# A delta-rule scan with one state product per two heads over all sequences, its blocks in halves, its projections tile by tile

**Profiler page.** One profiled execution on the slowest core, in us unless ns is written; L12 is line 12 of the kernel. 1 busy time (PEld: TensorE's weight loads), 2 busy tenths in 40 slices (PEclk: granted clock), 3 DMA queues, 4 the chain that ended last, 5 costly groups with the idle time before them and its releaser, 6 DMA issues. The chain is left out here.

```text
span 1201.3 us, 25481 instructions
## 1 busy us (share of the span) xinstructions
PE 955.7 (80%) x10099; PEld 580.7 (48%) x10099; DVE 617.3 (51%) x2049; ACT 460.6 (38%) x1057; POOL 200.0 (17%) x374
## 2 busy tenths in 40 slices
PE   4675830366653999998999889878999998989997
PEld 2443730355442555554897345433555554854443
DVE  1544437322222777773543535510777772837665
ACT  1443520021111466664322775553366665540000
POOL 0545102110000233332000300000133332300000
PEclk9888555665555899999987999979799999989999
DMA  4043350311223033201000000000000000200000
GB/s 107 12 88 63 94 160 15 129 48 39 78 50 69 1 79 124 48 1 57 24 1 19 5 1 1 1 1 1 1 2 1 1 2 1 72 1 14 18 18 22
DMA packets 44654, 44.16 MB, mean 37 GB/s; under 512 B 9628, under 2 KB 38520, under 8 KB 43896
## 3 DMA queue, kind: packets, MB, share of 16 engines
q1 hardware_dynamic: 38952, 36.23, 11.6%
q10 hardware_dynamic: 5104, 4.74, 1.8%
q0 software_dynamic: 480, 1.57, 0.4%
HBM read 23.51 MB, written 14.81 MB: 32 GB/s over the span
## 5 line engine op out<-in xcount | busy, mean ns | idle before, releaser
L739 DVE CUSTOM_DVE_ANT_0 l_masked_scores<-psum,mask_q_rows 128x384 bf16<-128x384 f32 (+3 forms) x512 | 225.4, 488 | 74.5 <-PE psum L686 73.0
L761 ACT ACTIVATE l_probs<-psum 128x512 f32<-128x512 f32 (+1 forms) x384 | 181.4, 524 | 158.0 <-PE psum L672 156.3
L774 POOL TENSOR_SCALAR_AFFINE_SELECT l_probs<-l_probs 128x256 f32<-128x256 f32 x256 | 101.0, 407 | 424.3 <-ACT l_probs L761 424.0
L686 PE MATMUL psum<-kb_heads,q_heads 32*128 32x384 f32 (+3 forms) x512 | 112.9, 501 | 15.9 <-DVE l_neg_max_rows L728 14.3
L2006 PE MATMUL psum<-expert_w,rows_32k 128*128 128x512 f32 x256 | 116.7, 609 | 1.4 <-PEq L44 1.4
L686 PE MATMUL psum<-l_k_heads,l_q_heads 32*128 32x384 f32 (+3 forms) x512 | 114.0, 506 | 4.2 <-DVE l_neg_max_rows L728 2.7
L672 PE MATMUL psum<-l_q_and_max,l_k_heads 32*128 32x256 f32 (+3 forms) x512 | 111.9, 474 | 3.1 <-DVE l_q_and_max L745 2.9
L672 PE MATMUL psum<-l_q_and_max,kb_heads 32*128 32x256 f32 (+3 forms) x512 | 111.1, 468 | 3.0 <-DVE l_q_and_max L745 2.8
L704 PE MATMUL psum<-l_probs,rows_32k 128*32 128x512 f32 (+3 forms) x1024 | 95.9, 452 | 2.6 <-POOL l_probs L774 2.6
L672 PEld LDWEIGHTS psum<-l_q_and_max,l_k_heads 32*128 32x128 f32 x512 | 57.4, 188 | 58.5 <-ACT l_probs L761 32.9
L672 PEld LDWEIGHTS psum<-l_q_and_max,kb_heads 32*128 32x128 f32 x512 | 56.3, 185 | 58.8 <-ACT l_probs L761 33.1
(11 more groups left out here) (313 smaller groups left out, 1583.1 us busy)
## 6 DMA issues: line engine op xcount, KB each, us to landing
gram_scratch<-rows_32k SPq DMA_DIRECT2D x4, 1024.0 KB, 6.8
rows_32k<-v_new SPq DMA_DIRECT2D x128, 32.0 KB
x_rows<-in_L_attn_x_dram SPq DMA_DIRECT2D x4, 512.0 KB
heads_scratch<-rows_32k SPq DMA_DIRECT2D x2, 1024.0 KB, 5.4
heads_scratch<-q_kb_T SPq DMA_DIRECT2D x2, 1024.0 KB, 5.5
inverse_scratch<-block_inv SPq DMA_DIRECT2D x1, 2048.0 KB, 6.3
q_heads<-heads_scratch SPq DMA_DIRECT2D x2, 1024.0 KB, 6.9
ent_w<-in_L_ffn_ent_w_dram SPq DMA_DIRECT2D x2, 1024.0 KB
```

Source lines behind the costliest of these rows:

```text
L686: mm = nc.tensor.matmul(ps[:, row_bank(G, u, i), o:o + w], QT(b, gq)[r, t * P:(t + 1) * P], KT(b, gq)[r, 0:w], start=True, stop=True)
L739: last = nc.vector.tensor_tensor_reduce(out=junk[:, ROW_AT[G, u] % 2, i, o:o + w], in0=ps[:, row_bank(G, u, i), o:o + w], in1=g.maskq[:, N ...
L761: nc.scalar.activation(PT[:, G % 2, 2 * (u % 2) + i, o:o + w], ps[:, e_bank(G, u, i), 0:w], ACT.Exp, scale=SCALE).then_inc(x_ok, 1)
L774: last = nc.gpsimd.affine_select(out=d, in_=d, pattern=[[0, 2], [1, P]], compare_op=ALU.is_ge, fill=0.0, base=0, channel_multiplier=-1)
```

**Old kernel.**

| | us |
|---|---|
| time, median of 3 (1208.12 to 1224.02) | 1211.26 |
| the profiled execution's own time | 1202.99 |
| span of the profiled execution | 1201.3 |
| TensorE busy in it (granted clock 0.842 of full speed on average) | 955.7 |
| VectorE busy | 617.3 |
| ScalarE busy | 460.6 |
| GpSimd busy | 200.0 |

**Reference program.**

```python
def step(S, inp):                       # chunks of rows, 16 heads of 16
    K, V, bt = inp
    A = jnp.tril(jnp.einsum('bhik,bhjk->bhij', K, K) * bt[:, :, None, :], -1)
    rhs = V - jnp.einsum('bhck,bhkv->bhcv', K, S)
    Vn = jax.scipy.linalg.solve_triangular(eye + A, rhs, lower=True)
    S = S + jnp.einsum('bhck,bhcv->bhkv', K * bt[..., None], Vn)
    return (S, Vn)
q = (x @ Wq).reshape(b, n, H, HD)
k = _l2norm((x @ Wk).reshape(b, n, H, HD))
v = (x @ Wv).reshape(b, n, H, HD)
beta = 2.0 * jax.nn.sigmoid(x @ Wb)
q, k = _rope(q), _rope(k)
v, _state = _kernel_regression(k, v, beta)      # lax.scan of step
k = k * beta[..., None]
# causal softmax attention of q, k, v, then @ Wo
```

**Change tried.** In the scan the state product takes all 128 partitions, that is all four sequences, in one product for two heads: the moving operand v_new holds each sequence's rows in columns of their own, with zeros elsewhere. A step has 8 such products instead of 32; the 32 products for v_new stay. ScalarE evicts 512 columns with their zeros, into a part of the buffer of V and K that is read no more. GpSimd adds the two masked halves of a tile into compact rows, and these are stored (64 stores instead of 128). In the blocks, heads go in two halves x, each with its own products, store, load, inversion, and products for UW. In the projections x is loaded by quarters, and each engine's loop runs tile by tile, with the query transposes 7 and the key transposes 8 tiles behind; the last group's keys are finished on VectorE instead of GpSimd.

```diff
--- before.py
+++ after.py
...
+        QLAG, KLAG, LAST = 7, 8, NG - 1
...
-            for b in range(B):
-                sp.dma_start(g.X[R * b:R * b + R, :, :], x_d[b].rearrange("(c i) d -> i c d", i=R)).then_inc(ld_x, 16)
...
+            def load_x(q):
+                for b in range(B):
+                    sp.dma_start(g.X[R * b:R * b + R, G4 * q:G4 * q + G4, :], x_d[b, P * q:P * q + P].rearrange("(c i) d -> i c d", i=R)).then_inc(ld_x[q], 16)
...
+            load_x(0)
+            load_x(1)
...
+            load_x(2)
+            load_x(3)
...
+            for c in range(NT + KLAG):
+                q, j = c // G4, c % G4
+                if c + 1 < NT:
+                    transposed(c + 1)
...
+                if c >= KLAG:
+                    k_operands(c - KLAG)
...
+                q, j = c // G4, c % G4
+                if c < NT:
...
+                    q_operands(c - QLAG)
+                if 0 < q <= NG:
+                    if j == 0:
+                        cosines_and_sums(q - 1)
...
+                        keys(q - 1)
+                        if q == NG:
+                            key_rows(dve, nc.vector, LAST)
+                    if j == 2:
+                        queries(q - 1)
...
             def xpose(c):
+                if c % G4 == 0:
+                    pe.wait_ge(ld_x[c // G4], 16 * B)
...
-            for c in range(NT):
+            for c in range(NT + KLAG):
                 if c + 1 < NT:
                     xpose(c + 1)
-                project(c)
-                if c % G4 == G4 - 1 and c >= G4:
-                    for j in range(G4):
-                        operands((c // G4 - 1) * G4 + j)
-            for j in range(G4):
-                operands((NG - 1) * G4 + j)
+                if c < NT:
+                    project(c)
+                if QLAG <= c < NT + QLAG:
+                    q_heads(c - QLAG)
+                if KLAG <= c:
+                    k_heads(c - KLAG)
...
+        VA = g.VK[:, :, :, :].rearrange("p c h e -> p (c h e)")[:, 0:NV * 2 * N].rearrange("p (v f x q b n) -> p v f x q b n", v=NV, f=2, x=2, q=2, b=B)
+        VC = sb("v_new_and_ones", [P, 2, H, 2 * HD])
+        IS = sb("eye_and_state", [P, 2, 2, B, 2, HD])
...
+        H2 = H // 2
+        AT = g.rows32k[:, :].rearrange("p (x f c n) -> p x f c n", x=2, f=2, c=NT)
+        L = sb("block_A", [P, 2, CH, H2, CH])
+        T = sb("block_inv", [P, 2, CH, H2, CH])
+        tmp = sb("update", [P, 64 * H2])
...
+        BUF, BEFORE, ROUND = (0, 1, 0, 1, 0, 1, 2, 0), (None, None, 0, 1, 2, 3, None, 4), (1, 1, 2, 2, 3, 3, 1, 4)
...
+        def load_blocks(eng, x, hf):
+            for i in range(2):
+                eng.wait_ge(gram_st[2 * x + i], 16)
             for b in range(B):
...
+                p0 = 2 * NT * b + hf
+                src = bass.AP(tensor=g.gram_d.tensor, offset=((x * P + R * b + CH * hf) * 2 + hf) * NT * P, ap=[[P, NT], [2 * NT * P, CH], [1, P]])
+                eng.dma_start(L[p0:p0 + 2 * NT - 1:2, x, :, :, :].rearrange("p j h i -> p j (h i)"), src).then_inc(l_ok[x], 16)
...
+            for u in range(2 * NP):
+                x = u // NP
...
+                for cc in range(2):
+                    for q in range(2):
+                        for j in range(4):
+                            kt = g.KT[SLOT * j:SLOT * j + HD, 2 * x + q, u % NP * 2 + cc, :]
+                            last = nc.tensor.matmul(ps[:, 4 * (u % 2) + j, (2 * cc + q) * P:(2 * cc + q + 1) * P], kt, kt, start=True, stop=True)
...
+            for u in range(2 * NP):
+                n, x = u // 2, u // NP
+                if u % 2 == 0:
+                    pe.wait_ge(td_ld[BUF[n]], 16 * 2 * B * ROUND[n])
+                if u >= 4:
+                    uw_copied(pe, u - 4)
...
+            for u in range(2 * NP):
+                dve.wait_ge(gram_ps, u + 1)
...
+            dve.wait_ge(bl_ok, 16 * 2 * B)
+            for x in range(2):
+                dve.wait_ge(l_ok[x], 16 * 2 * B)
+                for j in range(0, CH, 4):
...
+                for j in range(CH - 1):
+                    n_m, n_i = j + 1, CH - 1 - j
+                    t = bcast(tmp[:, :], [[H2 * n_i, n_m], [n_i, H2], [1, n_i]])
...
+                    nc.vector.tensor_tensor(t, a, tj, ALU.mult).then_inc(t_step, 1)
+                    dve.wait_ge(t_step, STEPS * x + 2 * j + 1)
+                    nc.vector.tensor_tensor(ti, ti, t, ALU.subtract).then_inc(t_step, 1)
+            for u in range(NP, 2 * NP, 2):
+                dve.wait_ge(uw_ps, u + 1)
+                uw_rows(nc.vector.tensor_copy, u).then_inc(uw_ok[0], 1)
...
+            for u in range(NP):
+                act.wait_ge(uw_ps, u + 1)
+                uw_rows(nc.scalar.copy, u).then_inc(uw_ok[1], 1)
+                if u in (1, 3):
+                    load_inverse(act, u // 2 + 2, 1)
...
+            for x in range(2):
+                for i in range(2):
+                    pool.wait_ge(gram_st[2 * x + i], 16)
+                nc.gpsimd.memset(g.rows32k[:, 4 * P * H2 * x:4 * P * H2 * (x + 1)], 0.0).then_inc(td_zero, 1)
...
+            for y in range(4):
+                x, o = y // 2, y % 2 * NT // 2
...
+                    sp.wait_ge(at_ok[i], 8 * (y + 1))
+                sp.dma_start(g.gram_d[x, :, :, o * P:(o + NT // 2) * P], AT[:, x, :, o:o + NT // 2, :].rearrange("p f c n -> p f (c n)")).then_inc(gram_st[y], 16)
+                if y == 1:
                     load_blocks(sp, 0, 0)
+                    load_blocks(sp, 0, 1)
             load_blocks(sp, 1, 0)
...
+            for x in range(2):
+                sp.wait_ge(t_step, STEPS * (x + 1))
+                sp.dma_start(g.inv_d[x], T[:, x, :, :, :].rearrange("p m h i -> p (m h i)")).then_inc(inv_st, 16)
+                for n in range(NT4 * x, NT4 * x + NT4):
+                    load_inverse(sp, n, 0)
...
+            pe.wait_ge(zero_ok, 1)
             for s in range(NB2):
...
                 for f in range(2):
...
-                                last = nc.tensor.matmul(ps[R * b:R * b + R, 4 * f + x, VO + 2 * HD * q:VO + 2 * HD * (q + 1)],
-                                                        UW[64 * x:64 * x + 64, 2 * f + q, c, R * b:R * b + R], IS[64 * x:64 * x + 64, f, b, :, q, :], start=True, stop=True)
+                                last = nc.tensor.matmul(ps[R * b:R * b + R, 4 + 2 * f + x, WB * q + W2 * b:WB * q + W2 * (b + 1)],
+                                                        UW[64 * x:64 * x + 64, 2 * f + q, c, R * b:R * b + R], IS[64 * x:64 * x + 64, f, q, b, :, :], start=True, stop=True)
...
                                 h0 = 4 * (2 * f + q) + 2 * x
-                                for b in range(B):
-                                    last = nc.tensor.matmul(ps[64 * x:64 * x + 64, 4 * f + b, 0:VO].rearrange("p (j q e) -> p j q e", j=2, q=2)[:, :, q, :],
-                                                            g.KBP[R * b:R * b + R, c, h0:h0 + 2, :].rearrange("p h e -> p (h e)"), VA[R * b:R * b + R, s % NV, h0:h0 + 2, 0:HD],
-                                                            start=True, stop=True)
+                                last = nc.tensor.matmul(ps[64 * x:64 * x + 64, f, WB * q:WB * (q + 1)], g.KBP[:, c, h0:h0 + 2, :].rearrange("p h e -> p (h e)"),
+                                                        VA[:, s % NV, f, x, q, :, :].rearrange("p b n -> p (b n)"), start=True, stop=True)
                         last.then_inc(su_ps[f], 1)
...
         def _(dve):
+            nc.vector.memset(ps[:, 4:8, 0:2 * WB], 0.0).then_inc(zero_ok, 1)
             for s in range(1, NB2):
                 for f in range(2):
                     if s > 1:
...
-                        st = IS[:, f, :, j, :, :].rearrange("p b q e -> p b (q e)")
-                        nc.vector.scalar_tensor_tensor(out=st, in0=ps[:, 4 * f:4 * f + 4, 2 * HD * j:2 * HD * (j + 1)], scalar=minus[:, j:j + 1], in1=st,
+                        st = IS[:, f, :, :, j, :].rearrange("p q b e -> p (q b) e")
+                        nc.vector.scalar_tensor_tensor(out=st, in0=ps[:, f, 0:2 * WB].rearrange("p (g j e) -> p g j e", j=2, e=HD)[:, :, j, :], scalar=minus[:, j:j + 1], in1=st,
...
@@ -551,41 +619,53 @@
...
-                        act.wait_ge(va_out[s % NV], 16 * B * (s // NV))
-                    nc.scalar.activation(VA[:, s % NV, 8 * f:8 * f + 8, 0:HD].rearrange("p (q x j) e -> p q x j e", q=2, x=2),
-                                         ps[:, 4 * f:4 * f + 2, VO:2 * VO].rearrange("p x (q j e) -> p q x j e", q=2, j=2), ACT.Copy,
+                        act.wait_ge(vc_ok, B * ((s - NV) // 2 + 1))
+                    nc.scalar.activation(VA[:, s % NV, f, :, :, :, :].rearrange("p x q b n -> p x (q b n)"), ps[:, 4 + 2 * f:6 + 2 * f, 0:2 * WB], ACT.Copy,
                                          scale=half[:, s % 2:s % 2 + 1]).then_inc(vn_ok[f], 1)
...
+            def chunk(c):
...
+                for f in range(2):
+                    pool.wait_ge(vn_ok[f], 2 * c + 2)
```

(165 more changed lines are left out.)

276 lines of the change are left out of this document (126 added, 150 removed).

**Forecast.** The first 378 us, mostly low-clock, wait more than they compute; the scan is a serial chain. 1211 - 21 (scan) - 25 (blocks) - 12 (projections) gives about 1153 us, 8 times in 10 between 1122 and 1182.

**After the run.** The edit saved 5.1% of the run time.

The changed kernel takes 1142.03 us (median of 4, 1140.21 to 1149.85) where the kernel before takes 1211.19 us (median of 4). The quotient of the medians is 0.943; the ratio estimated over the fast executions alone is 0.9485, 95% interval 0.9429 to 0.9541, so 5 to 6% faster. The profiled execution has a span of 1138.2 us, 63.1 us shorter. The profiled execution of before ran 8 us under its median, the one of after 2 us under its own.

What follows compares the result with a forecast made beforehand.

Steps and rivals of the forecast that it cites:

- Scan: 21 us forecast: Scan of 32 serial steps: from 120 us at 3.75 us a step to 96 us, plus 3 us for clearing psum and last additions.
- the gaps put down to issue: Scan: 33.7 us of TensorE gaps amid 64 small products a step; with 40 left, most of 1.1 us a step goes.
- the new step: Scan: a step of 3.0 us instead of 3.75, from fewer issue gaps against 0.2 us more for eviction.
- ScalarE's eviction: Scan: 512 columns instead of 128, 587 ns instead of 367, two a step, one on the chain, +0.2 us.
- Blocks: 25 us forecast: Blocks: halves overlap store and load, and UW products with inversion; -15 and -12 us, +2 us for inversion steps.
- The wait for the reloaded blocks: Blocks: of VectorE's 21.2 us wait, 15 us go as the first half's store and load run under second-half products.
- From the inversion's end to the last product of the inverses: Blocks: first half's products for UW run under the second half's inversion, -12 us.
- The inversion with its scaling: Blocks: the inversion has twice as many, shorter steps, +2 us.
- Projections: 12 us forecast: Projections: loading x by quarters and transposing operands tile by tile gives 6 us at the start and 6 us of gaps.
- The 6 us at the start: Projections: TensorE's late start behind the whole of x; loading by quarters gives 6 us.
- 6 us of gaps: Projections: 6 us of TensorE's gaps go, with TensorE busy 67.9 of 88 us before.
- The way to the other side: Scan: GpSimd's eight additions in two steps, 1387 ns each, set the pace; scan 178 us, kernel 1232 us; slower given 0.04.

**Why the prediction was right in its time, and wrong in several of its terms.**

The kernel went from 1211.19 to 1142.03 us because three stages lost their waits: the projections 25.3 us, the blocks 26.6 us, the scan 17.1 us between first products in the trace. With one of the three put back alone, in that order, the kernel took 1164.29, 1163.54 and 1158.12 us. The forecast was 1153 us, from 12, 25 and 21 us, so it fell 11 us short of the gain: the projections gave 13 us more than forecast and the blocks 2 us more, while the scan gave 4 us less. That the sum came no further off is in part luck.

**Scan: 21 us forecast, 17 us measured; the reason was right.** The forecast was that most of the gaps put down to issue, 33.7 us, would go with fewer products. They all went. They were TensorE's instruction stream: a step held 256 records (matmuls and weight loads as the profile counts them), and one 16 KB packet came for each step, every 3.9 us. With half of the old kernel's state products left out, 192 records a step, the gaps shrank to 6.9 us and the scan from 121 to 97.6 us, while those products' busy time stayed 36.5 us; and the gaps then moved from step to step as a period of 256 records makes them. The Trainium skill, page "Runtime: NRT & Kernel Launch", section "Instruction fetch mechanics", says that the stream is refilled in 16 KiB blocks of 256 instructions and that crossing a boundary is mostly hidden. The 31 packets of 0.51 MB in 31 steps agree with the block; that it is hidden does not hold here, where TensorE lost 33.7 of 121 us with 256 small instructions to a step of 3.9 us.

The term that was mis-sized is the new step, taken as 3.0 us and measured as 3.3 us. The forecast gave the state products no price of their own. Eight products of 128 columns over all 128 rows keep TensorE busy 1.98 us a step (61.4 us / 31), where 32 small ones kept it 1.18 us (36.5 / 31). ScalarE's eviction took 687 ns, not 587. The scan is now bound mostly by TensorE, busy 89 of 102 us at the low clock: with each new state product cut into four pieces those products were busy 69.9 us more and the scan took 69.6 us more. The forecast also read TensorE's 66.7 busy us from a window that began 10 us after the scan's first product and ended 9 us after its last; in the scan itself it was busy 71.9 of 121 us, which leaves the argument as it was.

**Blocks: 25 us forecast, 26.6 us measured.** The wait for the reloaded blocks went altogether (from 23.1 us between the last block product and the scaling to 1.9), 21 us rather than 15. From the inversion's end to the last product of the inverses with V and K (UW) the time fell from 29 to 19 us, 10 rather than 12. The inversion with its scaling grew from 31.0 to 37.4 us, 6.4 rather than 2: an instruction on half the elements took 544 ns where a whole one took 924. If its time is a fixed part and a part that goes with the elements, the fixed part is an estimated 164 ns (2 x 544 - 924), and with 30 instructions more that is 4.9 of the 6.4 us. The block products themselves took 2.4 us less (31.1 to 28.7), which the forecast did not have. Errors of opposite sign made the sum good.

**Projections: 12 us forecast, 25 us measured. This is the step that missed by most.** The 6 us at the start came as forecast (first transpose at 10.0 instead of 15.9 us). From the first transpose to the last projection 6 us of gaps were forecast, with no row named for that share of them, and 21 us were measured (84.1 to 63.2 us). The order in groups made TensorE wait at each of three new groups, 13.6 us in all (6.0, 3.8 and 3.8), for the copy of its first tile of x. In the two waits of 3.8 us ScalarE had first to do the last group's operand copies, an activation-table load of 1.28 us and the root of the key sums; in the one of 6.0 us the table load, and then it waited 3.4 us for VectorE's key sums. The granted clock was 0.50 to 0.53 behind each wait. The same four records, after the wait and later in the same group before the change, with the busy time and granted clock of the two stretches (0.50 and 1.00, the levels of 1.2 and 2.4 GHz):

```profile
62.27 3.78 PE L272 MATMUL psum<-l_wqkvb,l_xT 128*128 128x512 f32 x4 [3.81 <-ACT l_xT L123]
...
70.09 1.96 PE L272 MATMUL psum<-l_wqkvb,l_xT 128*128 128x512 f32 x4
...
62.20:66.05 3.85, 3.78 (x5) 1.70 (x6) 2.11 (x3) 0.02 (x1) 2.05 (x3) 0.50 0.83 124
70.05:72.05 2.00, 2.00 (x7) 1.03 (x6) 0.51 (x2) 0.00 (x0) 0.45 (x1) 1.00 0.00 0
```

After the change the waits for these copies are 4.6 us in all. In this stretch TensorE's idle time fell by 13.9 us (84.1 - 65.4 before, 63.2 - 58.4 after) and its busy time by 7.0 us, part of that because fewer products ran at 1.2 GHz: the granted clock of the stretch was 0.90 before and 0.97 after. The forecast put nothing on the clock. With all of the old projections put back 24.6 us of this stage returned; how much of it is the order, the loading or the keys on VectorE, no run separates. The Trainium skill, page "TensorE: Matmul & The Clock Gate", section "Part 1: The HAM clock gate", says that a gate passes half or all of the clock's pulses by how busy the engine has been. The trace agrees: 3.78 us at a granted 0.50 behind an idle time of 3.8 us, against 1.96 us at 1.00 without one. The tail after the last projection did not shrink (32 us before, 33 after), although the last keys moved to VectorE from GpSimd.

**The way to the other side** was GpSimd's additions as the scan's pace. They took 447 ns each, not 1387, and 55 of the scan's 102 us. The row that priced them has 512 elements a partition, the additions 128.

After the three stages 69 us were gained; 6 us of them are missing in the span, since the later stages took 5.9 us longer in that execution, at a granted clock of 0.91 instead of 0.93. Their instructions are the same, and over eight executions they took 818 to 828 us; what sets their clock was not tested.

**What to carry to other kernels.**

A gap put down to issue that returns every 256 records is a sign of the instruction stream; here it stood at the same record of every round because a round had 256 of them. Count the records of a round, compare the instruction packets with the rounds, and leave out some products to see whether the gap moves. Merging small products removed it here, but price the merged product first: the zeros are multiplied too, and here the products' busy time rose from 36.5 to 61.4 us. Where an engine waits at each turn of a group, count the wait and what the clock loses behind it.

**What the runs showed of the hardware.**

- Where TensorE waited for its instruction stream in every step, blocks of 256 records followed each other in 3.5 to 4.6 us, 3.8 us on average, with a gap of 1.1 us on average. Where a block lasted 4.4 us (each new product in two pieces), 5.1 us (the changed kernel) or 5.5 us (in four pieces), there was no gap. By its share of the DMA engines (1.8% of 16 engines over 121 us, 31 packets) a packet's own transfer is an estimated 1.1 us; what the rest of the 3.8 us is, no run shows.
- A record of a product over 128 rows into 64 partitions, in fp32 at the low clock, kept TensorE busy 124 ns with 128 columns (61.4 us / 496), 64 ns with 64 (63.0 / 992) and 66 ns with 32 (131.3 / 1984). That the weight load sets the floor is likely, as it was busy 127.2 us in the last case, but no run changes it alone.
- With half of the old small state products left out (32 rows, 32 columns, two of four sequences) those that stayed kept TensorE busy as long, 36.5 us.
- TensorE stayed at a granted clock of 0.50 (1.2 GHz) through a scan in which it was busy 89.08 of 102.4 us.
